# Gate and up products of a quantised feed-forward part: integer weights used as they are, the factor 1/127 applied afterwards

## The chip, the cores and the metric

The kernel runs on all 8 NeuronCores of one Trainium2 chip, each on 256 of the 2048 tokens. The cores don't talk to each other. The metric is the device time in microseconds of the slowest core; three runs of the kernel before gave 109.86, 110.04 and 110.09 us, a median of 110.04.

## The reference, cut to what matters

A multi-head latent attention (8 heads, compressed keys and values) with residual and layer norm, then a gated feed-forward part with integer weights, residual and layer norm:

```python
x = layernorm(x + attn(x))          # x: 1 x 2048 x 128
wg = w_gate.astype(f32) * (1/127)   # w_gate, w_up: int32 in -127..127, 384 x 128
wu = w_up.astype(f32) * (1/127)
wd = w_down.astype(f32) * (1/127)   # 128 x 384
gate = einsum('bsd,hd->bsh', x, wg)
up   = einsum('bsd,hd->bsh', x, wu)
h = silu(gate) * up
x = layernorm(x + einsum('bsh,dh->bsd', h, wd))
```

The feed-forward input of one core is 256 tokens by 128 features; the hidden width of 384 makes three blocks of 128 units.

## The kernel before, in words

One instruction stream is written out by hand for each engine, with semaphores between them. There is no planner: the order of the work is the order of the lines in each engine's block.

*Attention.* After the inputs are in, a loop runs over `NG` = 32 steps g, four for each of 8 heads. In a step TensorE makes the score products of four blocks of keys (lines 756 and 757), the pieces from which the row maxima of a later head come (line 720), and once a head the products of probabilities and values (lines 765 and 772) and the projection of an earlier head (line 828). ScalarE takes the exponential (line 439), VectorE the maxima of the pieces (line 474) and the sum over heads (line 521), GpSimd folds the probabilities for their row sums (lines 342 and 351). A piece has to wait until VectorE has taken the maximum of the piece two before it.

*Exact products.* TensorE's fast f32 format (`F32R`) rounds its operands. Where f32 precision is wanted, a value is split into a rounded part (hi) and the rest (lo), and hi·hi, lo·hi and hi·lo are added in PSUM: three passes in place of one. The down products and the projection use plain f32 instead, which the profile shows as two passes for each matmul.

*The feed-forward weights* arrive as int32 in `wint`: 384 columns of gate, 384 of up, 3 x 128 of down. They are prepared during attention. ScalarE multiplies all 1152 columns by `WSCALE` = 1/127 into `wffn` at step g = 5 (line 443), and at g = 9 rounds the 768 columns of gate and up into `wffn_hi` (line 447). VectorE subtracts to get `wffn_lo` at g = 14 (line 584).

*The tail.* After the last head: layer norm (VectorE's statistics, the power -0.5 on GpSimd, line 361, VectorE's normalisation, line 540), two transposes on TensorE (948), ScalarE's rounding to `x1T_hi` (462), VectorE's rest `x1T_lo` (631). Then for each of three blocks k of hidden units, gate ahead of up: three passes (lines 956, 957, 961) into a PSUM bank of their own. ScalarE takes Silu of the gate bank (465), VectorE multiplies with the up bank to `hid` (637), and TensorE adds up the down products of both token tiles (965). In TensorE's order all gate and up passes stand ahead of the first down product. VectorE adds the residual (641) and normalises again, and SyncE writes the two output tiles (283).

A warming loop of 11 matmuls on constants (line 943) stands between attention and the transposes.

Of the kernel before, what the change touches and what calls it, by code (L numbers as in the profile page):

```python
# [6 lines left out]
F32R = mybir.dt.float32r  # L7
I32 = mybir.dt.int32
BF16 = mybir.dt.bfloat16
ALU = mybir.AluOpType  # L10
ACT = mybir.ActivationFunctionType
# [5 lines left out]
def attention_ffn(nc, x, xT, latw, qw, wqr, vw, ffw, out):  # L17
# [7 lines left out]
    P = 128  # L25
    T, D = x.shape
# [8 lines left out]
    TT = T // P  # L35
# [5 lines left out]
    STEPS = KT // A  # L41
    NG = HEADS * STEPS
    STEP = [divmod(g, STEPS) for g in range(NG)]
    H = ffw.shape[1] // 3
    HT = H // P
# [5 lines left out]
    WSCALE = float(np.float32(1.0 / 127.0))  # L51
# [16 lines left out]
    Q_EARLY = 3  # L68
    PROJECT_STEP, SHIFT_STEP, ROW_STEP, QUERY_STEP = 0, 1, 2, 3

    WFFN_AT, WHI_AT, WLO_AT = STEPS + 1, 2 * STEPS + 1, 3 * STEPS + ROW_STEP

    def queries_in(g):

# [4 lines left out]
    with ctx:  # L79
        def sb(name, shape, dt=F32):  # L80
            return ctx.enter_context(nc.sbuf_tensor(name, shape, dt))
# [4 lines left out]
        def sem(name):  # L86
            return ctx.enter_context(nc.semaphore(name))
# [17 lines left out]
        vw_sb = sb("vw_sb", list(vw.shape))  # L105
        uv_sb, bv_sb, wo_sb, bo_sb = views(vw_sb, (HEADS, R), (HEADS,), (HEADS, D), (D,))
        wint = sb("wint", [P, 2 * H + HT * D], I32)
        wffn = sb("wffn", [P, 2 * H + HT * D])
        wffn_hi = sb("wffn_hi", [P, 2 * H], F32R)
        wffn_lo = sb("wffn_lo", [P, 2 * H], F32R)  # L110


        ident = sb("ident", [P, P])
# [67 lines left out]
        wqr_ok, qhi_late = sem("wqr_ok"), sem("qhi_late")  # L181
        wvo_ps, wvo_ok = sem("wvo_ps"), sem("wvo_ok")
        resid_ok = sem("resid_ok")
        wffn_ok, wffn_hi_ok, wffn_lo_ok = sem("wffn_ok"), sem("wffn_hi_ok"), sem("wffn_lo_ok")
        piece_ok, piece_max = sem("piece_ok"), sem("piece_max")
        mx_ok, shift_ok, row_ok, row_in = (sem(n) for n in ("mx_ok", "shift_ok", "row_ok", "row_in"))
        score_ok, pf_ok, pv_ok = sem("score_ok"), sem("pf_ok"), sem("pv_ok")
# [25 lines left out]
        def bank(n):  # L213

            return (score[0], score[1], mscore)[n // 2][:, (n % 2) * CH:(n % 2 + 1) * CH]
# [147 lines left out]
        @block.scalar  # L363
        def _(act):
            act.dma_start(qw_sb[:, :], qw).then_inc(in_qw, 16)
            act.dma_start(wqr_sb[:, :, :], wqr).then_inc(in_qr, 16)

            def keys_hi(c):

                act.wait_ge(k_ps, c + 1)  # L370
                nc.scalar.activation(k_hi2[:, chunk(c)], bank(c), ACT.Identity, bias=bk_sb).then_inc(khi_ok, 1)

            def keys_f(c):
                nc.scalar.activation(k_f[:, chunk(c)], bank(c)[0:FEAT, :], ACT.Identity, bias=bk_sb[0:FEAT]).then_inc(kf_ok, 1)  # L374

            def queries(hd):

                act.wait_ge(q_ps, queries_due(hd))
                nc.scalar.copy(q_hh[:, head_cols(hd)], query_ps(hd)).then_inc(qhh_ok, 1)  # L379
                if hd >= Q_EARLY:  # L380

                    nc.scalar.copy(q_hl[0:FEAT, head_cols(hd)], query_ps(hd)[0:FEAT, :]).then_inc(qhi_late, 1)


            act.wait_ge(const, CONST_ALL)
            nc.scalar.copy(ident_r[:, :], ident[:, :]).then_inc(ident_ok, 1)
            act.wait_ge(wq_ps, 1)
            wq_out = misc[0:RB, 0:HEADS * RB].rearrange("p (h c) -> p h c", h=HEADS)
            for r in range(2):
                nc.scalar.copy(wq[:, :, r, 0:R], wq_out[:, :, 0:R]).then_inc(wq_ok, 1)  # L390
            nc.scalar.copy(uw[:, :], wq_out[:, :, R]).then_inc(wq_ok, 1)

            act.wait_ge(cq_ps, 1)
            nc.scalar.activation(cq[:, :], ctx_ps[0:RB, 0:T], ACT.Identity, bias=bdq_sb[0:RB]).then_inc(cq_ok, 1)
            keys_hi(0)
            queries(0)
            keys_hi(1)
            keys_hi(2)
            keys_f(0)
            keys_hi(3)  # L400
            keys_f(1)
            queries(1)
            keys_f(2)
            keys_f(3)

            def output_weights(n):
                act.wait_ge(wvo_ps, n + 1)
                nc.scalar.copy(wvo[:, n * HEADS // 2:(n + 1) * HEADS // 2, :],
                               ctx_ps[:, :].rearrange("p (h d) -> p h d", h=HEADS // 2)).then_inc(wvo_ok, 1)

            def shift_row(hd):

                act.wait_ge(row_ok, hd + 1)
                nc.scalar.copy(q_hm[FEAT:FEAT + 1, head_cols(hd)], row_ps(hd)).then_inc(row_in, 1)

            def context(hd):

                act.wait_ge(ones_ok, hd + 1)
                nc.scalar.copy(ctx_sb[:, hd, :], ctx_ps[:, :]).then_inc(ctx_ok, 1)  # L419

            def last_context():

                act.wait_ge(pv_ok, HEADS)
                nc.scalar.copy(ctx_sb[:, HEADS - 1, 0:T], ctx_ps[:, 0:T]).then_inc(ctx_ok, 1)
                act.wait_ge(ones_ok, HEADS)
                nc.scalar.copy(ctx_sb[SUM:P, HEADS - 1, T:2 * T], sums_ps(HEADS - 1)).then_inc(sum_out, 1)

            shift_row(0)
            output_weights(0)
            act.wait_ge(val_ps, KT)  # L430
            nc.scalar.copy(vals[:, :, :], bank(2).rearrange("p (t c) -> p t c", t=KT)).then_inc(vals_ok, 1)
            for g, (hd, s) in enumerate(STEP):

                act.wait_ge(score_ok, g + 1)
                if g >= NP:

                    act.wait_ge(pv_ok, (g - NP) // STEPS + 1)
                    act.wait_ge(half_ok, g - NP + 1)
                nc.scalar.activation(p_f[g % NP][:, :], score[g % 2][:, :], ACT.Exp, scale=SCALE).then_inc(pf_ok, 1)  # L439
                if g == WFFN_AT:  # L440

                    act.wait_ge(in_ffn, 16)
                    nc.scalar.mul(wffn[:, :], wint[:, :], WSCALE).then_inc(wffn_ok, 1)
                if g == WHI_AT:

                    act.wait_ge(wffn_ok, 1)
                    nc.scalar.copy(wffn_hi[:, :], wffn[:, 0:2 * H]).then_inc(wffn_hi_ok, 1)
                if s == 1 and hd:
                    context(hd - 1)
                if g == 1:  # L450
                    queries(2)
                    output_weights(1)
                if queries_in(g) is not None:
                    queries(queries_in(g))

            nc.scalar.activation(junk[:, :], mhalf[:, 0:1], ACT.Silu)
            last_context()

            for t in range(TT):

                act.wait_ge(x1T_ps, t + 1)
                nc.scalar.copy(x1T_hi[:, t * P:(t + 1) * P], (ctx_ps, misc)[t][:, 0:P]).then_inc(x1T_ok, 1)
            for k in range(HT):
                act.wait_ge(gate_ok, k + 1)
                nc.scalar.activation(sil[:, k, :], bank(2 * k)[:, 0:T], ACT.Silu).then_inc(sil_ok, 1)

        @block.vector
        def _(dve):
# [90 lines left out]
            for g, (hd, s) in enumerate(STEP):  # L559
# [18 lines left out]
                    queries_lo(queries_in(g))  # L578
                if s == ROW_STEP and hd and hd + Q_EARLY - 1 < HEADS:
                    queries_hi(hd + Q_EARLY - 1)  # L580
                if g == WLO_AT:

                    dve.wait_ge(wffn_hi_ok, 1)
                    nc.vector.tensor_tensor(wffn_lo[:, :], wffn[:, 0:2 * H], wffn_hi[:, :],
                                            ALU.subtract).then_inc(wffn_lo_ok, 1)
                pieces = pieces_at[g][PRE[2] if g == 0 else 0:]
                if s == SHIFT_STEP and hd + 1 < HEADS:

# [44 lines left out]
            for k in range(HT):  # L633

                dve.wait_ge(sil_ok, k + 1)
                dve.wait_ge(up_ok, k + 1)
                nc.vector.tensor_tensor(hid[:, k, :], bank(2 * k + 1)[:, 0:T], sil[:, k, :], ALU.mult).then_inc(hid_ok, 1)
            for t in range(TT):

                dve.wait_ge(down_ok, t + 1)  # L640
# [4 lines left out]
        def _(pe):  # L645
# [302 lines left out]
                nc.tensor.transpose((ctx_ps, misc)[t][:, 0:P], resid[:, t, :], ident[:, :]).then_inc(x1T_ps, 1)  # L948

            pe.wait_ge(wffn_hi_ok, 1)  # L950
            pe.wait_ge(wffn_lo_ok, 1)
            pe.wait_ge(x1T_ok, TT)
            for k in range(HT):
                for off, n, done in ((0, 2 * k, gate_ok), (H, 2 * k + 1, up_ok)):
                    o, units = bank(n)[:, 0:T], slice(off + k * P, off + (k + 1) * P)
                    nc.tensor.matmul(o, wffn_hi[:, units], x1T_hi[:, :], start=True, stop=False)
                    nc.tensor.matmul(o, wffn_lo[:, units], x1T_hi[:, :], start=False, stop=False)
                    if n == 0:

                        pe.wait_ge(x1T_lo_ok, TT)  # L960
                    nc.tensor.matmul(o, wffn_hi[:, units], x1T_lo[:, :], start=False, stop=True).then_inc(done, 1)
            for k in range(HT):
                pe.wait_ge(hid_ok, k + 1)
                for t in range(TT):
                    last = nc.tensor.matmul((ctx_ps, misc)[t][:, 0:D], hid[:, k, t * P:(t + 1) * P],
                                            wffn[:, 2 * H + k * D:2 * H + (k + 1) * D], start=(k == 0), stop=(k == HT - 1))
                    if k == HT - 1:
                        last.then_inc(down_ok, 1)

# [53 lines left out]
```

## Time and profile before

| | before |
|---|---|
| median of three runs | 110.04 us (109.86 to 110.09) |
| the profiled execution, slowest core | 110.1 us |
| its span, first to last instruction (core 5) | 108.3 us |
| spans of the eight cores | 107.1 to 108.3 us |
| mean granted TensorE clock of the cores | 0.987 to 1.000 |
| TensorE, VectorE, ScalarE, GpSimd busy | 92, 62, 51, 68% |

"Busy" is the union of an engine's instructions; PEld is the load of the stationary operand, which can run beside the matmul ahead of it, and a matmul's recorded duration runs on through the array, so the distance from one start to the next tells TensorE's pace. PEclk is the granted clock as a share of 2.4 GHz. A bracket at the end of a timeline row gives the idle time of the engine ahead of the instruction and what ended it. The chain of waits follows back from the last instruction to what released it.

### The profile page before, as it was taken

How to read it: one execution, taken by the hardware profiler on the slowest of the kernel's cores; microseconds unless marked ns; L12 is line 12 of the kernel's file. 1: busy time of each engine (PE TensorE's matmuls, PEld its weight loads, DVE VectorE, ACT ScalarE, POOL GpSimd, SP SyncE). 2: the span in 40 equal slices, each digit the busy share in tenths (PEclk: the TensorE clock that was granted, in tenths of full speed). 3: DMA queues.
4: the chain of work that ended last, by engine and by line, in shares of the span. 5: the costliest groups of instructions: out<-in, count | busy, mean ns of one | idle time of the engine just before them, and what ended most of it. 6: DMA issues, size and time to landing. Idle time of an engine off the chain costs nothing.

```text
span 108.3 us, 2333 instructions; the slowest of 8 cores (107.1 to 108.3 us)
## 1 busy us (share of the span) xinstructions
PE 99.7 (92%) x873; PEld 71.5 (66%) x873; DVE 67.1 (62%) x158; ACT 55.4 (51%) x81; POOL 73.2 (68%) x86
## 2 busy tenths in 40 slices
PE   6989999999999999999999999999999999996920
PEld 2344446965795886697598679759867958563910
DVE  5202969387779579569779956965980022954451
ACT  3245572862667497277159329706635838711400
POOL 2027359709999879969969995995999999202020
PEclk9999999999999999999999999999999999999999
DMA  0899700010000000000010000001000000000001
GB/s 7 254 304 296 254 5 6 0 31 0 0 6 0 1 0 6 3 1 0 3 7 3 0 0 0 0 6 1 0 6 0 0 0 0 6 0 0 0 3 48
DMA packets 5983, 3.41 MB, mean 31 GB/s; under 512 B 4273, under 2 KB 5011, under 8 KB 5972
## 3 DMA queue, kind: packets, MB, share of 16 engines
q1 hardware_dynamic: 5784, 2.96, 10.7%
q10 hardware_dynamic: 188, 0.30, 0.9%
q8 instruction: 7, 0.11, 0.4%
q14 instruction: 4, 0.03, 0.1%
HBM read 2.88 MB, written 0.13 MB: 28 GB/s over the span
## 4 chain that ended last, share of the span: by engine, by line
PE 70%; DMA 9%; issue 8%; DVE 7%; SPq 1%; POOLq 1%; POOL 1%; DVEq 0%
PE mscore L720 16%; PE ctx_ps L765 14%; PE score L756 13%; PE score L757 12%; DMA xT_sb<-in_xT 5%; DVE mx_part L474 4%; DMA q_hm<-shift 4%; PE score L656 3%; PE misc L828 3%; PE ctx_ps L678 2%; PE misc L663 2%; PE score L670 1%; SPq L265 1%; PE mscore L772 1%; DVE shift L486 1%
## 5 line engine op out<-in xcount | busy, mean ns | idle before, releaser
L474 DVE TENSOR_REDUCE mx_part<-mscore 128x1 f32<-128x512 f32 x64 | 41.2, 685 | 15.2 <-PE mscore L720 14.6
L342 POOL TENSOR_TENSOR p_half<-p_f 128x512 f32<-128x512 f32 x30 | 38.5, 1282 | 5.3 <-ACT p_f L439 5.3
L439 ACT ACTIVATE p_f<-score 128x1024 f32<-128x1024 f32 x32 | 32.2, 1027 | 14.4 <-PE score L757 13.6
L756 PE MATMUL score<-q_hl,k_hi 128*128 128x256 f32 x128 | 32.4, 288 | 0.5 <-DMA q_hm<-shift 0.5
L757 PE MATMUL score<-q_hm,k_lo 65*128 65x256 f32 x128 | 31.8, 284 | 0.0
L756 PEld LDWEIGHTS score<-q_hl,k_hi 128*128 128x128 f32 x128 | 24.4, 191 | 2.5 <-DMA q_hm<-shift 1.0
L720 PE MATMUL mscore<-k_hi,q_hh 128*128 128x512 f32 x64 | 25.0, 440 | 0.9
L757 PEld LDWEIGHTS score<-q_hm,k_lo 65*128 65x128 f32 x128 | 24.4, 191 | 0.6
L351 POOL TENSOR_TENSOR p_fold<-p_half 128x256 f32<-128x256 f32 x30 | 22.3, 744 | 2.4
L765 PE MATMUL ctx_ps<-p_f,vals 128*32 128x256 f32 x256 | 18.9, 382 | 0.0
L720 PEld LDWEIGHTS mscore<-k_hi,q_hh 128*128 128x128 f32 x64 | 11.0, 189 | 9.3 <-issue 8.5
L765 PEld LDWEIGHTS ctx_ps<-p_f,vals 128*32 128x32 f32 x256 | 9.3, 109 | 6.3 <-DVE resid L575 0.2
L772 PE MATMUL ctx_ps<-p_fold,ones 128*32 128x256 f32 x56 | 13.2, 379 | 0.0
L419 ACT COPY ctx_sb<-ctx_ps 128x512 f32<-128x512 f32 x7 | 4.1, 587 | 14.7 <-PE ctx_ps L772 14.7
L361 POOL TENSOR_TENSOR rstd<-veps,mhalf 128x2 f32<-128x2 f32 x2 | 1.4, 702 | 11.4 <-DVE veps L536 11.4
L648 PE MATMUL mscore<-busy_w 128*128 128x512 bf16 x22 | 7.4, 506 | 1.1 <-DVE per_row L544 1.1
L493 DVE TENSOR_TENSOR q_hl<-misc,q_hh 64x256 fp32r<-64x256 f32 x8 | 3.4, 428 | 6.9 <-ACT q_hh L379 6.8
L299 POOL TENSOR_TENSOR k_lo<-k_f,k_hi 64x512 fp32r<-64x512 f32 x4 | 5.0, 1276 | 3.0 <-ACT k_f L374 3.0
L772 PEld LDWEIGHTS ctx_ps<-p_fold,ones 128*32 128x32 f32 x56 | 6.2, 110 | 0.0
L648 PEld LDWEIGHTS mscore<-busy_w 128*128 128x128 bf16 x22 | 2.5, 120 | 4.6 <-issue 2.5
L521 DVE SCALAR_TENSOR_TENSOR resid<-misc,rden,resid 128x128 f32<-128x128 f32 x14 | 4.3, 347 | 1.5 <-PE misc L828 1.3
L656 PE MATMUL score<-xT_sb,latw_sb 128*128 128x512 f32 x8 | 4.4, 631 | 0.0
(113 smaller groups left out, 95.6 us busy)
## 6 DMA issues: line engine op xcount, KB each, us to landing
xT_sb<-in_xT SPq DMA_DIRECT2D x4, 256.0 KB, 5.8
vw_sb<-in_vw SPq DMA_DIRECT2D x1, 708.0 KB, 8.6
wint<-in_ffw SPq DMA_DIRECT2D x1, 576.0 KB, 9.6
qw_sb<-in_qw ACTq DMA_DIRECT2D x1, 264.0 KB, 4.3
q_hm<-shift SPq DMA_DIRECT2D x14, 0.5 KB, 2.1
den<-ctx_sb SPq DMA_DIRECT2D x14, 0.5 KB, 2.0
resid<-in_x SPq DMA_DIRECT2D x1, 128.0 KB, 8.8
out<-resid SPq DMA_DIRECT2D x2, 64.0 KB, 1.6
```

Of the source, the lines that this page charges most:

```text
L299: nc.gpsimd.tensor_tensor(k_lo1[0:FEAT, chunk(c)], k_f[:, chunk(c)], k_hi2[0:FEAT, chunk(c)], ALU.subtract).then_inc(klo_ok, 1)
L342: nc.gpsimd.tensor_tensor(p_half[g % 4][:, :], p_f[g % NP][:, 0:2 * T], p_f[g % NP][:, 2 * T:4 * T], ALU.add).then_inc(half_ok, 1)
L351: nc.gpsimd.tensor_tensor(p_fold[g % NF][:, :], p_half[g % 4][:, 0:T], p_half[g % 4][:, T:2 * T], ALU.add).then_inc(fold_ok, 1)
L439: nc.scalar.activation(p_f[g % NP][:, :], score[g % 2][:, :], ACT.Exp, scale=SCALE).then_inc(pf_ok, 1)
L474: nc.vector.reduce_max(mx_part[:, hd * TT + t, c:c + 1], bank(4 + n % 2), AX.X).then_inc(piece_max, 1)
L648: nc.tensor.matmul(dst, busy_w[:, :], busy_w[:, 0:1].to_broadcast([P, CH]), start=True, stop=True)
L656: nc.tensor.matmul(bank(c), wk_sb, xT_sb[:, chunk(c)], start=True, stop=True).then_inc(k_ps, 1)
L720: nc.tensor.matmul(bank(4 + n % 2), q_hh[:, tile * P:(tile + 1) * P], k_hi2[:, chunk(c)], start=True, stop=True).then_inc(piece_ok, 1)
L756: nc.tensor.matmul(o, k_hi2[:, kt], q_hl[:, head_cols(hd)], start=True, stop=False)
L757: last = nc.tensor.matmul(o, k_lo1[:, kt], q_hm[:, head_cols(hd)], start=False, stop=True)
L765: return nc.tensor.matmul(ctx_ps[q * R:(q + 1) * R, 0:T], vals[:, kt, :], p_f[g % NP][:, a * T:(a + 1) * T], start=(kt < VG - 1 or kt == K ...
L772: return nc.tensor.matmul(sums_ps(STEP[g][0]), ones[:, :], p_fold[g % NF][:, :], start=(s == 0), stop=(s == STEPS - 1), skip_group_check=True)
```

## The change

The gate and up weights are whole numbers of at most 127 and are used as such: `wffn_hi` is made from `wint` directly, and `wffn_lo` with its subtraction and its pass is gone. The factor 1/127 is applied to the products: as the scale inside Silu for gate, and as a second operation in VectorE's multiplication for up. Only the down weights are still multiplied ahead. The passes of a block are ordered anew: gate hi, up hi, gate lo, up lo.

```diff
-    WFFN_AT, WHI_AT, WLO_AT = STEPS + 1, 2 * STEPS + 1, 3 * STEPS + ROW_STEP
+    WFFN_AT, WHI_AT = STEPS + 1, 2 * STEPS + 1
...
-                    nc.scalar.mul(wffn[:, :], wint[:, :], WSCALE).then_inc(wffn_ok, 1)
+                    nc.scalar.mul(wdown[:, :], wint[:, 2 * H:], WSCALE).then_inc(wffn_ok, 1)
                 if g == WHI_AT:
-                    act.wait_ge(wffn_ok, 1)
-                    nc.scalar.copy(wffn_hi[:, :], wffn[:, 0:2 * H]).then_inc(wffn_hi_ok, 1)
+                    nc.scalar.copy(wffn_hi[:, :], wint[:, 0:2 * H]).then_inc(wffn_hi_ok, 1)
...
-                nc.scalar.activation(sil[:, k, :], bank(2 * k)[:, 0:T], ACT.Silu).then_inc(sil_ok, 1)
+                nc.scalar.activation(sil[:, k, :], bank(2 * k)[:, 0:T], ACT.Silu, scale=WSCALE).then_inc(sil_ok, 1)
...
-                if g == WLO_AT:
-                    dve.wait_ge(wffn_hi_ok, 1)
-                    nc.vector.tensor_tensor(wffn_lo[:, :], wffn[:, 0:2 * H], wffn_hi[:, :],
-                                            ALU.subtract).then_inc(wffn_lo_ok, 1)
...
-                nc.vector.tensor_tensor(hid[:, k, :], bank(2 * k + 1)[:, 0:T], sil[:, k, :], ALU.mult).then_inc(hid_ok, 1)
+                nc.vector.scalar_tensor_tensor(out=hid[:, k, :], in0=bank(2 * k + 1)[:, 0:T], scalar=WSCALE, in1=sil[:, k, :],
+                                               op0=ALU.mult, op1=ALU.mult).then_inc(hid_ok, 1)
...
             pe.wait_ge(wffn_hi_ok, 1)
-            pe.wait_ge(wffn_lo_ok, 1)
+            pe.wait_ge(wffn_ok, 1)
             pe.wait_ge(x1T_ok, TT)
             for k in range(HT):
+                for off, n in ((0, 2 * k), (H, 2 * k + 1)):
+                    nc.tensor.matmul(bank(n)[:, 0:T], wffn_hi[:, off + k * P:off + (k + 1) * P], x1T_hi[:, :],
+                                     start=True, stop=False)
+                if k == 0:
+                    pe.wait_ge(x1T_lo_ok, TT)
                 for off, n, done in ((0, 2 * k, gate_ok), (H, 2 * k + 1, up_ok)):
-                    o, units = bank(n)[:, 0:T], slice(off + k * P, off + (k + 1) * P)
-                    nc.tensor.matmul(o, wffn_hi[:, units], x1T_hi[:, :], start=True, stop=False)
-                    nc.tensor.matmul(o, wffn_lo[:, units], x1T_hi[:, :], start=False, stop=False)
-                    if n == 0:
-                        pe.wait_ge(x1T_lo_ok, TT)
-                    nc.tensor.matmul(o, wffn_hi[:, units], x1T_lo[:, :], start=False, stop=True).then_inc(done, 1)
+                    nc.tensor.matmul(bank(n)[:, 0:T], wffn_hi[:, off + k * P:off + (k + 1) * P], x1T_lo[:, :],
+                                     start=False, stop=True).then_inc(done, 1)
...
-                                            wffn[:, 2 * H + k * D:2 * H + (k + 1) * D], start=(k == 0), stop=(k == HT - 1))
+                                            wdown[:, k * D:(k + 1) * D], start=(k == 0), stop=(k == HT - 1))
```

## Rows read from the trace of the kernel before

**Rows 1.** The page: share of the engines; columns: busy us, share, instructions.

```profile
PE 99.7 (92%) x873; PEld 71.5 (66%) x873; DVE 67.1 (62%) x158; ACT 55.4 (51%) x81; POOL 73.2 (68%) x86
```

**Rows 2.** The chain of waits in order of time: start us, us, engine, tile, line.

```profile
97.61 0.71 POOL rstd L361
98.32 6.39 issue
104.71 0.74 POOLq L79
```

**Rows 3.** Windows, core 5, the feed-forward stage: us, busy (count) by engine, granted clock.

```profile
99.70:103.60 3.90, 3.73 (x30) 3.57 (x30) 1.80 (x7) 1.15 (x3) 0.00 (x0) 1.00 0.01 2
```

**Rows 4.** Timeline of the feed-forward stage: start us, us, engine, line, operation, [idle before].

```profile
99.67 0.29 DVE L631 TENSOR_TENSOR x1T_lo<-misc,x1T_hi 128x128 fp32r<-128x128 f32 x1
...
100.02 0.19 PEld L961 LDWEIGHTS score<-x1T_lo,wffn_hi 128*128 128x128 f32 x1
100.10 0.31 PE L961 MATMUL score<-x1T_lo,wffn_hi 128*128 128x256 f32 x1
...
100.44 0.39 ACT L465 ACTIVATE sil<-score 128x256 f32<-128x256 f32 x1 [0.80 <-PE score L961]
...
100.87 0.42 DVE L637 TENSOR_TENSOR hid<-score,sil 128x256 f32<-128x256 f32 x1 [0.90 <-ACT sil L465]
...
101.87 0.38 ACT L465 ACTIVATE sil<-mscore 128x256 f32<-128x256 f32 x1 [0.33 <-PE mscore L961]
101.90 0.28 PE L961 MATMUL mscore<-x1T_lo,wffn_hi 128*128 128x256 f32 x1
101.90 0.31 PEld L965 LDWEIGHTS ctx_ps<-wffn,hid 128*128 128x128 f32 x2
...
102.29 0.42 DVE L637 TENSOR_TENSOR hid<-mscore,sil 128x256 f32<-128x256 f32 x1 [0.29 <-ACT sil L465]
...
102.80 0.30 PEld L965 LDWEIGHTS ctx_ps<-wffn,hid 128*128 128x128 f32 x2
...
103.33 0.29 DVE L641 TENSOR_TENSOR resid<-ctx_ps,resid 128x128 f32<-128x128 f32 x1 [0.62 <-PE ctx_ps L965]
```

**Rows 5.** Timeline of VectorE in heads 2 and 3, around line 584.

```profile
47.86 1.29 DVE L474 TENSOR_REDUCE mx_part<-mscore 128x1 f32<-128x512 f32 x2 [0.91 <-PE mscore L720]
...
56.15 0.94 DVE L584 TENSOR_TENSOR wffn_lo<-wffn,wffn_hi 128x768 fp32r<-128x768 f32 x1
57.14 1.29 DVE L474 TENSOR_REDUCE mx_part<-mscore 128x1 f32<-128x512 f32 x2
```

**Rows 6.** Timeline of TensorE: the same two pieces of heads 1, 2 and 3.

```profile
38.14 0.62 PE L720 MATMUL mscore<-k_hi,q_hh 128*128 128x512 f32 x2
...
47.42 0.62 PE L720 MATMUL mscore<-k_hi,q_hh 128*128 128x512 f32 x2
...
56.70 0.62 PE L720 MATMUL mscore<-k_hi,q_hh 128*128 128x512 f32 x2
```

**Rows 7.** Timeline of ScalarE around lines 443 and 447.

```profile
33.63 1.15 ACT L443 ACTIVATE wffn<-wint 128x1152 f32<-128x1152 int32 x1
35.82 0.59 ACT L419 COPY ctx_sb<-ctx_ps 128x512 f32<-128x512 f32 x1 [1.03 <-PE ctx_ps L772]
...
42.40 0.83 ACT L447 CAST wffn_hi<-wffn 128x768 fp32r<-128x768 f32 x1
45.09 0.59 ACT L419 COPY ctx_sb<-ctx_ps 128x512 f32<-128x512 f32 x1 [1.87 <-PE ctx_ps L772]
```

**Rows 8.** Groups by line: shapes xcount | busy us, mean ns | idle before.

```profile
L439 ACT ACTIVATE p_f<-score 128x1024 f32<-128x1024 f32 x32 | 32.2, 1027 | 14.4 <-PE score L757 13.6 <-POOL p_half L342 0.8
...
L521 DVE SCALAR_TENSOR_TENSOR resid<-misc,rden,resid 128x128 f32<-128x128 f32 x14 | 4.3, 347 | 1.5 <-PE misc L828 1.3
...
L486 DVE TENSOR_SCALAR shift<-mx,u 128x1 fp32r<-128x1 f32 x16 | 3.6, 269 | 0.4
...
L536 DVE TENSOR_SCALAR veps<-mv 128x2 f32<-128x2 f32 x2 | 0.3, 169 | 0.1
```

More of the change, by code:

```diff
@@ L107, in attention_ffn @@
         wint = sb("wint", [P, 2 * H + HT * D], I32)
-        wffn = sb("wffn", [P, 2 * H + HT * D])
+        wdown = sb("wdown", [P, HT * D])
         wffn_hi = sb("wffn_hi", [P, 2 * H], F32R)
-        wffn_lo = sb("wffn_lo", [P, 2 * H], F32R)
         ident = sb("ident", [P, P])
@@ L183, in attention_ffn @@
         resid_ok = sem("resid_ok")
-        wffn_ok, wffn_hi_ok, wffn_lo_ok = sem("wffn_ok"), sem("wffn_hi_ok"), sem("wffn_lo_ok")
+        wffn_ok, wffn_hi_ok = sem("wffn_ok"), sem("wffn_hi_ok")
         piece_ok, piece_max = sem("piece_ok"), sem("piece_max")
```

## The prediction

> **What bounds the kernel now.** I read the page first, for which engine is full; then the chain of waits, for where the end is decided; then windows and the timeline of the last ten microseconds, since the change's matmuls run there; and last the timelines of the middle, where three preparing instructions are cut or shortened. The page shows TensorE busy for 92% of the span, VectorE for 62%, ScalarE for 51% [rows 1]. That is an average. The chain of waits is no help for the stage that changes: it steps from GpSimd's first `rstd` at 98.32 over 6.39 us of "issue" to the second one [rows 2], and inside this hole lies the whole feed-forward part. So the reader has to open the hole with the timeline.
>
> There, from 99.70 to 103.60, TensorE is busy 3.73 of 3.90 us at granted clock 1.00 (its 2.4 GHz level), with 30 matmul passes [rows 3]: 18 of gate and up, then 12 of the down products (two passes for each of the six plain f32 matmuls). The third gate pass starts at 100.10 and the eighteenth at 101.90 [rows 4], 15 intervals in 1.80 us, so 0.12 us a pass. The loads of the down passes start at 101.90 (first) and 102.80 (ninth) [rows 4], 8 intervals in 0.90 us, 0.1125 each. Beside TensorE runs a second chain, gate, Silu, multiplication. The last Silu starts at 101.87, the last multiplication at 102.29 and takes 0.42 us [rows 4]. From VectorE's end to a weight load that waits for it takes 0.06 us: x1T_lo ends at 99.67 + 0.29 = 99.96, the load that needs it starts at 100.02 [rows 4]. So the last hid is usable at 102.29 + 0.42 + 0.06 = 102.77, and the load that needs it starts at 102.80. TensorE's own order ends last, but by 0.03 us only. Whatever is taken from TensorE here is worth no more than the Silu chain gives.
>
> **The change part by part.** *Six passes out of eighteen.* On TensorE alone that is 6 x 0.12 = 0.72 us: the last up pass would be through, and the first down load free, at 101.90 - 0.72 = 101.18. But the down products need hid. The first three passes stay where they are: the first two need only x1T_hi, the third waits for x1T_lo, before as after, and it closes the first gate bank in both. So the first Silu (100.44) and the first multiplication (100.87) [rows 4] don't move. The last gate bank is closed by pass 15 before and by pass 11 after (4 passes a k, gate before up): 4 x 0.12 = 0.48 us earlier. The last Silu then starts at 101.39 and the last multiplication at 101.81. The Silus are 0.48 us apart, over the 0.39 us that one takes [rows 4], so ScalarE keeps up; up's last pass is one behind gate's and is never the later input.
>
> *The order of the passes.* Now the two hi passes go to two banks and the two lo passes return to them. No row has this pattern for these operands. The nearest is the down products, which go over to the other bank after every two passes at 0.1125 us each [rows 4]. I take 0.12; ends are 0.1125 and 0.15, a guess of a quarter more, kept for the range.
>
> *The multiplication gets a factor.* A tensor_tensor of 128x256 takes 0.42 us [rows 4]. No row shows scalar_tensor_tensor at this size with a constant factor. At 128x128 with a factor for each partition it takes 347 ns [rows 8], against 0.29 us for the plain addition from PSUM [rows 4], 0.056 more. Is this the second operation or the fetch of the factor? tensor_scalar with two factors in memory takes 269 ns for one column, with a constant 169 ns for two [rows 8]: 0.05 for each fetched factor, which explains nearly all of the 0.056. So the lower end is 0.42 us. For the upper end all but the smallest fixed part (0.169) is put on the columns: (347 - 169) / 126 = 1.41 ns each, and 256 columns take 0.169 + 254 x 0.00141 = 0.53 us. I take 0.43, as the two differences agree so well.
>
> *Silu gets a scale.* Exp at L439 has one already: 1027 ns for 1024 columns [rows 8], against 0.385 for 256 in Silu; that is 0.84 ns a column and leaves 0.17 us fixed for either. Nothing to pay.
>
> *The sum at the end.* Hid 0 is usable at 100.87 + 0.43 + 0.06 = 101.36, after TensorE is free (101.18): it now waits 0.18 us. Four down loads take it to 101.81. Hid 1: its multiplication started midway between 100.87 and 102.29, at 101.58, and moves up by two passes to 101.34, usable at 101.83; four loads to 102.28. Hid 2: 101.81 + 0.43 + 0.06 = 102.30. The later is 102.30, against 102.80 before: 0.50 us gained, of the 0.72. What is late next is the chain gate, Silu, multiplication, with TensorE 0.02 behind. From there on (VectorE's addition at 103.33 and the second normalisation [rows 4, 2]) every step hangs on its predecessor and moves by the same amount, output transfers too. With the multiplication at 0.53 us, ScalarE is no longer the pace but VectorE: three in a row from 100.87 end at 102.46, usable at 102.52, gain 0.28. With 0.42 and passes of 0.1125 the gain is 0.51 plus 8 x 0.0075 = 0.57.
>
> The row says 0.12 us a pass. The Trainium skill ("TensorE: Matmul & The Clock Gate", section "Back-to-back issue gap") has an isolated warm matmul follow the last after N/2.4 + 2.5 ns, which is 0.109 for 256 columns, as an estimate; by it the last gate would move by 0.44 and the gain would be 0.46. The measured spacing is used.
>
> *wffn_lo goes from VectorE.* L584 runs 0.94 us at 56.15, and the next maximum starts at 57.14. One head earlier, without it, VectorE stood idle 0.91 us in the same place and its maximum started at 47.86 [rows 5]: 9.28 later in one case as in the next, with TensorE's piece at 38.14, 47.42 and 56.70, 9.28 apart both times [rows 6]. TensorE's piece at 56.70 is what the maximum waits for anyway. So the subtraction fills a gap to its rim and costs 0.00; it never was late. Without it VectorE waits there. The bounds: 0 from these rows, 0.94 if the rows deceived.
>
> *ScalarE's multiplication shrinks* from 1152 to 384 columns: 768 x 0.84 ns = 0.64 us of its 1.15. Behind it stands the copy of the context, for which ScalarE waits 1.03 us more for TensorE [rows 7]. The conversion to wffn_hi keeps 768 columns, now reads integers and loses a wait satisfied long ago; 1.87 us of idle time follow it [rows 7], so even at double its 0.83 us it is covered. Both at nothing; a gain is excluded by the same idle times. TensorE's wait for wffn_lo becomes one for wdown, ready 65 us earlier. Nothing is moved past a DMA queue, and no transfer changes.
>
> Against the profiled execution, 110.1 us (108.3 of span and 1.8 around it), this gives 109.6. The median of the three runs is 110.04, 0.06 lower; from it 110.04 - 0.50 = 109.54.
>
> **The rivals.** (a) *The new order of passes costs what it saves.* If going from bank to bank stretches a pass to 0.15 us, the eight intervals from the third to the eleventh pass last 1.20 instead of 12 x 0.12 = 1.44, and the gain is 0.26; at 0.18 it is nil. About 109.9. For it: no row has the pattern. Against: the down products change banks at 0.1125.
>
> (b) *The middle pays too.* If VectorE's 0.94 us came off, 108.6. Against it stand the equal periods [rows 6]; for it only that VectorE is busy up to the very rim there.
>
> (c) *Slower: TensorE's clock falls before the down products.* The change takes six busy passes and adds 0.18 us of waiting just ahead of them. The granted clock is 1.00 throughout now [rows 3]. At the lower level the 12 down passes would take twice 12 x 0.1125, 1.35 us more, less the 0.50: 110.9. It decides from the point where the stage's lesser activity is noticed before its last load; as soon as three of the twelve passes ran slow (0.34) most of the gain would be gone. The Trainium skill's same page (section "What's actually happening") says that the clock follows how busy the array has recently been, which is this rival's mechanism. Against: the stage stays busy but for 0.2 us.
>
> (d) *The factor is dear.* At its upper bound 109.76; this is still faster and belongs to the forecast's range.
>
> **How the numbers follow.** Forecast with (d): 0.80, its own range 109.4 to 109.8. (a): 0.10. (b): 0.05. (c): 0.05. About 0.2%, 0.22 us, is what a measurement can tell from no change, so faster means below 109.82. The forecast gives nearly all of its 0.80, (b) 0.05 and (a) a fifth of its share: 0.85 faster, 0.10 same, 0.05 slower. The range runs from 109.30 (gain 0.57 and 0.15 of scatter between runs) to 109.85, and leaves out (b), (c) and the rest of (a).
>
> **What would show it.** In the profile after: 12 passes between x1T_hi's end and the first down load, 0.12 apart; three Silus 0.48 apart, of unchanged 0.385; multiplications of 0.42 to 0.45; down products that wait for VectorE instead of following at once; the ninth down load some 2.70 us after the third gate pass became 2.20; in the middle a 0.9 us wait of VectorE in head 3 and a period of still 9.28. A multiplication near 0.53, a granted clock under 1.00 before the last down pass, passes over 0.13 apart, or a shorter head 3 would prove a step wrong.

## The result, and the profile after

| | before | changed |
|---|---|---|
| median | 109.96 us (6 runs, 109.83 to 110.09) | 109.50 us (6 runs, 109.36 to 111.79) |
| ratio of the two | | 0.9961, 95% interval 0.9944 to 0.9977 |
| profiled execution / its span | 110.1 / 108.3 us | 109.74 / 108.0 us |
| from first to second normalisation, each of 8 cores | 7.11 to 7.12 us | 6.58 to 6.60 us |

The kernel is 0.43 us faster (0.25 to 0.62 by the interval). The forecast was 0.50 us and 109.54 us. Slow runs, over 1.5% above the fastest of their kernel, are left out of every ratio: 111.79 us here (without it the median is 109.47), and below 117.21 us of the kernel without warming and 115.65 and 119.47 us of the kernel before.

The last line of the table is the sharpest measure here. It is taken in the traces, core by core, from the start of VectorE's first normalisation to the start of its second, and holds the feed-forward stage with the statistics of the second normalisation. It is free of the start-up, which differs by some tenths of a microsecond from core to core and from run to run. It fell by 0.51 to 0.53 us on every core, 0.52 between the medians. In the timeline of VectorE before (core 5), columns as in [rows 4], the two ends are these:

```profile
98.35 0.60 DVE L540 TENSOR_SCALAR resid<-resid,mv,rstd 128x128 f32<-128x128 f32 x2 [0.82 <-POOL rstd L361]
...
105.47 0.60 DVE L540 TENSOR_SCALAR resid<-resid,mv,rstd 128x128 f32<-128x128 f32 x2 [0.81 <-POOL rstd L361]
```

And here is the whole stage in the changed kernel, on core 7, its slowest. "x2" joins two neighbouring instructions of one line:

```profile
98.53 0.60 DVE L538 TENSOR_SCALAR resid<-resid,mv,rstd 128x128 f32<-128x128 f32 x2 [0.82 <-POOL rstd L360]
...
100.19 0.30 PEld L955 LDWEIGHTS score<-x1T_lo,wffn_hi 128*128 128x128 f32 x2
100.27 0.42 PE L955 MATMUL score<-x1T_lo,wffn_hi 128*128 128x256 f32 x2
...
100.61 0.85 ACT L463 ACTIVATE sil<-score 128x256 f32<-128x256 f32 x2 [0.80 <-PE score L955]
...
101.03 0.89 DVE L630 SCALAR_TENSOR_TENSOR hid<-score,sil 128x256 f32<-128x256 f32 x2 [0.90 <-ACT sil L463]
...
101.24 0.40 PE L955 MATMUL mscore<-x1T_lo,wffn_hi 128*128 128x256 f32 x2
101.51 0.30 PEld L960 LDWEIGHTS ctx_ps<-wdown,hid 128*128 128x128 f32 x2
...
101.56 0.38 ACT L463 ACTIVATE sil<-mscore 128x256 f32<-128x256 f32 x1
...
101.98 0.42 DVE L630 SCALAR_TENSOR_TENSOR hid<-mscore,sil 128x256 f32<-128x256 f32 x1
101.98 0.30 PEld L960 LDWEIGHTS ctx_ps<-wdown,hid 128*128 128x128 f32 x2
...
102.45 0.30 PEld L960 LDWEIGHTS ctx_ps<-wdown,hid 128*128 128x128 f32 x2
...
102.98 0.29 DVE L635 TENSOR_TENSOR resid<-ctx_ps,resid 128x128 f32<-128x128 f32 x1 [0.58 <-PE ctx_ps L960]
...
105.12 0.60 DVE L538 TENSOR_SCALAR resid<-resid,mv,rstd 128x128 f32<-128x128 f32 x2 [0.81 <-POOL rstd L360]
```

Set beside [rows 4], from the third gate pass (100.10 before, 100.27 now): the first Silu comes 0.34 us later in both, the first multiplication 0.77 and 0.76. The last Silu came 1.77 us later and now comes 1.29 us later, 0.48 less. The ninth down load came after 2.70 and now comes after 2.18, 0.52 less. From it to VectorE's addition it is 0.53 in both. The three blocks of down products began at intervals of 0.45 with no gap before; now each begins when its hid is ready, at 101.51, 101.98 and 102.45, 0.47 apart like the Silus. For the last, 101.98 + 0.42 is 102.40, and the load starts 0.05 later.

TensorE's windows over this stage, columns as in [rows 3]: 24 passes where there were 30, and the clock granted in full (1.00, its 2.4 GHz level).

```profile
99.80:103.30 3.50, 3.21 (x24) 2.97 (x24) 1.93 (x7) 1.17 (x4) 0.00 (x0) 1.00 0.01 2
```

The middle, timelines of VectorE and ScalarE, to be read against [rows 5] and [rows 7]:

```profile
48.02 1.29 DVE L472 TENSOR_REDUCE mx_part<-mscore 128x1 f32<-128x512 f32 x2 [0.91 <-PE mscore L714]
...
57.32 1.29 DVE L472 TENSOR_REDUCE mx_part<-mscore 128x1 f32<-128x512 f32 x2 [0.91 <-PE mscore L714]
```

```profile
33.79 0.51 ACT L442 ACTIVATE wdown<-wint 128x384 f32<-128x384 int32 x1
35.98 0.59 ACT L418 COPY ctx_sb<-ctx_ps 128x512 f32<-128x512 f32 x1 [1.68 <-PE ctx_ps L766]
...
42.56 0.82 ACT L445 CAST wffn_hi<-wint 128x768 fp32r<-128x768 int32 x1
```

Where the 0.94 us subtraction stood, VectorE now waits 0.91 us for TensorE. The maxima of heads 2 and 3 are 9.30 us apart here (48.02 and 57.32), against 9.28 before; on the other seven cores of the changed kernel it is 9.28 or 9.29. ScalarE's multiplication is shorter by 0.64 us and its wait behind it longer by 0.65 (1.03 to 1.68). What was cut there turned into waiting, nearly one for one.

### The profile page after: what moved, and what is told of

It is laid out like the page before. It is cut to its first block, busy times and chain, and to the rows that moved or that the text cites. A ratio compares the mean times of both kernels' runs of the same rounds, so it can differ in the third digit from the quotient of the medians.

```text
span 108.0 us, 2320 instructions; the slowest of 8 cores (106.7 to 108.0 us)
## 1 busy us (share of the span) xinstructions
PE 98.9 (92%) x867; PEld 70.8 (66%) x867; DVE 66.3 (61%) x157; ACT 54.7 (51%) x81; POOL 73.2 (68%) x86
## 4 chain that ended last, share of the span: by engine, by line
PE 70%; DMA 9%; issue 7%; DVE 7%; SPq 1%; POOLq 1%; POOL 1%; DVEq 0%
PE mscore L714 16%; PE ctx_ps L759 14%; PE score L750 13%; PE score L751 13%; DMA xT_sb<-in_xT 5%; DVE mx_part L472 4%; DMA q_hm<-shift 4%; PE score L650 3%; PE misc L822 3%; PE ctx_ps L672 2%; PE misc L657 2%; PE score L664 1%; SPq L264 1%; PE mscore L766 1%; DVE shift L484 1%
```

## The experiments

Eight kernels, with 6 to 12 runs each (4 without warming). The kernel before ran beside each, the changed kernel did not, so its row is to be compared by the ratio and the interval. In the text "interval" means the time from first to second normalisation (median of the eight cores in the trace): 7.12 us before, 6.60 changed.

| kernel | median, us | ratio to before (95%) | interval, us |
|---|---|---|---|
| changed | 109.50 | 0.9961 (0.9944 to 0.9977) | 6.60 |
| bank by bank | 109.52 | 0.9951 (0.9935 to 0.9967) | 6.59 |
| factor in the down weights | 109.52 | 0.9948 (0.9931 to 0.9965) | 6.59 |
| subtraction back | 109.48 | 0.9944 (0.9925 to 0.9963) | 6.59 |
| third pass back | 110.19 | 1.0018 (0.9997 to 1.0038) | 7.12 |
| halves | 109.40 | 0.9942 (0.9922 to 0.9961) | 6.42 |
| gates first | 109.48 | 0.9950 (0.9934 to 0.9966) | 6.58 |
| halves and gates first | 109.26 | 0.9932 (0.9916 to 0.9948) | 6.40 |
| no warming | 111.78 | 1.0160 (1.0130 to 1.0189) | 8.71 |

The kernel before had a median of 109.96 beside the changed one, 110.06 beside the first four variants (the next section's) and 110.00 beside the last four. A ratio's interval reaches about 0.2 us to either side. So the device times can't confirm an expectation of 0.05 us; where one is judged below, the interval in the traces does it, which lies within 0.03 us on all cores of a kernel (not without warming).

### Which part of the change carries the gain

**The third pass comes back.** All other parts of the change stay: the scale in Silu, the factor in the multiplication, ScalarE's short instruction. The lines below stand in place of the changed kernel's loop over its passes, which they remove.

```diff
+                if g == 3 * STEPS + ROW_STEP:
+                    dve.wait_ge(wffn_hi_ok, 1)
+                    nc.vector.tensor_tensor(wffn_lo[:, :], wint[:, 0:2 * H], wffn_hi[:, :], ALU.subtract).then_inc(wffn_lo_ok, 1)
...
+                for off, n, done in ((0, 2 * k, gate_ok), (H, 2 * k + 1, up_ok)):
+                    o, units = bank(n)[:, 0:T], slice(off + k * P, off + (k + 1) * P)
+                    nc.tensor.matmul(o, wffn_hi[:, units], x1T_hi[:, :], start=True, stop=False)
+                    nc.tensor.matmul(o, wffn_lo[:, units], x1T_hi[:, :], start=False, stop=False)
+                    if n == 0:
+                        pe.wait_ge(x1T_lo_ok, TT)
+                    nc.tensor.matmul(o, wffn_hi[:, units], x1T_lo[:, :], start=False, stop=True).then_inc(done, 1)
```

Expected:

> The subtraction and the six passes with wffn_lo back, in the order before; the values of wffn_lo are now all zero, since the integers are exact. Scale in Silu, factor in the multiplication and the short ScalarE multiplication stay. Theory: the passes carry the whole gain, so the time is that of the kernel before within 0.05 us (0.43 to 0.5 slower than the changed kernel), not 0.72 slower as TensorE's own sum would have it; from third gate pass to ninth down load 2.70 us. Rival (some of the gain came from ScalarE's shorter instruction): 0.1 us or more under the kernel before.

Measured: 110.19 us, ratio 1.0018 with 1 inside the interval, and in the traces the 7.12 us of before (7.10 to 7.12 on the cores). Its timeline, from the third gate pass:

```profile
100.14 0.31 PE L959 MATMUL score<-x1T_lo,wffn_hi 128*128 128x256 f32 x1
...
102.31 0.42 DVE L634 SCALAR_TENSOR_TENSOR hid<-mscore,sil 128x256 f32<-128x256 f32 x1 [0.28 <-ACT sil L464]
...
102.83 0.30 PEld L963 LDWEIGHTS ctx_ps<-wdown,hid 128*128 128x128 f32 x2
```

From pass to ninth load it is 2.69 us, as before (2.70), with the new form of the multiplication in it. So the six passes carry the whole gain. And they carry 0.52 us, not the 0.72 that TensorE's own sum would promise.

**The subtraction comes back**, the first hunk of the diff above without its semaphore, its result used by nobody. Expected:

> The changed kernel with VectorE's subtraction of 128x768 at step 14 again, its result used by nobody. Theory (it filled a gap while VectorE waits for TensorE): the time of the changed kernel within 0.05 us, head 3 as long as its neighbours, 9.28 us. Rival (part of the gain came from the middle): 0.1 us or more slower, and a longer head 3.

Measured: ratio 0.9944, interval 6.59, no worse than the changed kernel. VectorE's timeline:

```profile
47.81 1.29 DVE L473 TENSOR_REDUCE mx_part<-mscore 128x1 f32<-128x512 f32 x2 [0.91 <-PE mscore L718]
...
56.11 0.94 DVE L582 TENSOR_TENSOR wffn_lo<-wint,wffn_hi 128x768 fp32r<-128x768 int32 x1
57.09 1.29 DVE L473 TENSOR_REDUCE mx_part<-mscore 128x1 f32<-128x512 f32 x2
```

The maximum comes 9.28 us after its counterpart of the head before, as in [rows 5], and no sooner without the subtraction (9.28 to 9.30). Rival (b), a gain in the middle, falls.

**The factor moves out of the multiplication.**

```diff
-                    nc.scalar.mul(wdown[:, :], wint[:, 2 * H:], WSCALE).then_inc(wffn_ok, 1)
+                    nc.scalar.mul(wdown[:, :], wint[:, 2 * H:], WSCALE * WSCALE).then_inc(wffn_ok, 1)
...
-                nc.vector.scalar_tensor_tensor(out=hid[:, k, :], in0=bank(2 * k + 1)[:, 0:T], scalar=WSCALE, in1=sil[:, k, :],
-                                               op0=ALU.mult, op1=ALU.mult).then_inc(hid_ok, 1)
+                nc.vector.tensor_tensor(hid[:, k, :], bank(2 * k + 1)[:, 0:T], sil[:, k, :], ALU.mult).then_inc(hid_ok, 1)
```

Expected:

> The changed kernel with a plain tensor_tensor for hid again; up's factor is folded into the down weights (1/127 squared there). Theory: the constant factor in VectorE's multiplication is free, both forms take 0.42 us, so the time is that of the changed kernel within 0.05 us. Rival (the second operation costs up to 0.1 us each): multiplications shorter by 0.05 to 0.1 us and an end earlier by as much, 0.05 to 0.1 us.

Measured: ratio 0.9948, interval 6.59. The plain form in its timeline:

```profile
101.50 0.42 DVE L630 TENSOR_TENSOR hid<-mscore,sil 128x256 f32<-128x256 f32 x1
```

0.42 us, as the form with the factor in the changed kernel. The constant factor is free.

**The order of the passes goes back to bank by bank.**

```diff
-                for off, n in ((0, 2 * k), (H, 2 * k + 1)):
+                for off, n, done in ((0, 2 * k, gate_ok), (H, 2 * k + 1, up_ok)):
                     nc.tensor.matmul(bank(n)[:, 0:T], wffn_hi[:, off + k * P:off + (k + 1) * P], x1T_hi[:, :],
                                      start=True, stop=False)
-                if k == 0:
-                    pe.wait_ge(x1T_lo_ok, TT)
-                for off, n, done in ((0, 2 * k, gate_ok), (H, 2 * k + 1, up_ok)):
+                    if n == 0:
+                        pe.wait_ge(x1T_lo_ok, TT)
```

Expected:

> The changed kernel with the passes bank by bank again (gate hi, gate lo, up hi, up lo), still without the wffn_lo passes. Theory (the chain last gate pass, Silu, multiplication, last down products sets the end): the second pass now waits for x1T_lo, starts at the same moment as the third did, and from there to the last gate pass it is 8 intervals of 0.12 us in either order; so within 0.05 us of the changed kernel, 0.43 us under the kernel before (ratio 0.996). Rival (the new order itself gave or cost something, by going from bank to bank or by the filled wait): 0.1 us or more away from the changed kernel, and a spacing other than 0.12 in the trace.

Measured: ratio 0.9951, interval 6.59. Its timeline around the second pass:

```profile
99.72 0.19 PEld L949 LDWEIGHTS score<-x1T_hi,wffn_hi 128*128 128x128 f32 x1 [0.61 <-issue]
...
99.99 0.19 PEld L953 LDWEIGHTS score<-x1T_lo,wffn_hi 128*128 128x128 f32 x1
...
101.04 0.28 PE L953 MATMUL mscore<-x1T_lo,wffn_hi 128*128 128x256 f32 x1
```

The second load waits for x1T_lo, 0.27 us after the first. The last gate pass (the tenth) starts 1.05 us after that load. In the changed kernel the third pass's load stood at 100.19, and the last gate pass came at 101.24, 1.05 us after the load too. The new order fills the wait with up's first pass, but that pass is not one the end waits for. Rival (a), a dearer pass, falls with it: 0.97 us for eight intervals in the changed kernel is 0.121 each, against 0.12.

### Where the other 0.2 us went

**Halves.** If each block of down products waits for hid, a hid that is ready sooner must help, with the same work on TensorE.

```diff
-                nc.scalar.activation(sil[:, k, :], bank(2 * k)[:, 0:T], ACT.Silu, scale=WSCALE).then_inc(sil_ok, 1)
+                for t in range(TT):
+                    nc.scalar.activation(sil[:, k, t * P:(t + 1) * P], bank(2 * k)[:, t * P:(t + 1) * P], ACT.Silu, scale=WSCALE).then_inc(sil_ok, 1)
...
-                dve.wait_ge(sil_ok, k + 1)
...
-                nc.vector.scalar_tensor_tensor(out=hid[:, k, :], in0=bank(2 * k + 1)[:, 0:T], scalar=WSCALE, in1=sil[:, k, :],
-                                               op0=ALU.mult, op1=ALU.mult).then_inc(hid_ok, 1)
+                for t in range(TT):
+                    half = slice(t * P, (t + 1) * P)
+                    dve.wait_ge(sil_ok, k * TT + t + 1)
+                    nc.vector.scalar_tensor_tensor(out=hid[:, k, half], in0=bank(2 * k + 1)[:, half], scalar=WSCALE, in1=sil[:, k, half],
+                                                   op0=ALU.mult, op1=ALU.mult).then_inc(hid_ok, 1)
...
-                pe.wait_ge(hid_ok, k + 1)
                 for t in range(TT):
+                    pe.wait_ge(hid_ok, k * TT + t + 1)
```

Expected:

> The changed kernel with Silu and multiplication in halves of 128 tokens, each down product waiting for its own half only. Theory (the end hangs on hid's way from bank to bank, TensorE waits 0.15 to 0.2 us ahead of the down products and 0.02 to 0.03 between them): hid of the first half is ready 0.24 us sooner, TensorE starts the down products as soon as it is through with up (0.15 us sooner), and is then the bound: 0.15 to 0.2 us faster than the changed kernel (ratio to before about 0.994). Rival (TensorE's passes alone set the time, or the second instruction's fixed cost eats it): no gain or slower, up to 0.1 us.

Measured: interval 6.42 (6.41 to 6.43 on the cores), 0.18 us less than changed. The ratio, 0.9942, agrees in direction, but its own interval overlaps with that of the changed kernel: the traces show this gain, the device times don't yet.

```profile
101.22 0.40 PE L958 MATMUL mscore<-x1T_lo,wffn_hi 128*128 128x256 f32 x2
101.33 0.31 PEld L963 LDWEIGHTS ctx_ps<-wdown,hid 128*128 128x128 f32 x2
...
102.25 0.30 PEld L963 LDWEIGHTS ctx_ps<-wdown,hid 128*128 128x128 f32 x2
```

The first down load now follows on the last gate and up pass, 0.11 us after the start of the last pair of lo passes, where the changed kernel had 0.27 (101.24 to 101.51): a wait of 0.16 us. The eight intervals to the ninth load take 0.92, near TensorE's own 0.90.

**Gates first.** Gate 1 and gate 2 move ahead of the up passes that nobody needs yet. The list below takes the place of the loop over the blocks; 0 stands for a hi pass, 1 for a lo pass.

```diff
+            hidden = [("g", 0, 0), ("u", 0, 0), ("g", 0, 1), ("g", 1, 0), ("g", 1, 1), ("u", 0, 1),
+                      ("g", 2, 0), ("g", 2, 1), ("u", 1, 0), ("u", 1, 1), ("u", 2, 0), ("u", 2, 1)]
+            for n, (what, k, lo) in enumerate(hidden):
+                if n == 2:
+                    pe.wait_ge(x1T_lo_ok, TT)
...
```

Expected:

> The changed kernel with gate 1 and gate 2 moved ahead of the later up passes (order g0 u0 g0 g1 g1 u0 g2 g2 u1 u1 u2 u2). Theory: hid 2 is ready some 0.2 us sooner, but the down products start no sooner (hid 0 is where it was) and TensorE needs 12 x 0.1125 us for them from there, so only the small waits between them go: 0.03 to 0.05 us faster than the changed kernel, hardly measurable. Rival (the last Silu alone decides): 0.2 us faster.

Measured: interval 6.58, 0.02 less than changed.

```profile
100.79 0.39 ACT L463 ACTIVATE sil<-mscore 128x256 f32<-128x256 f32 x1
...
101.11 0.30 PEld L960 LDWEIGHTS ctx_ps<-wdown,hid 128*128 128x128 f32 x2
...
102.02 0.30 PEld L960 LDWEIGHTS ctx_ps<-wdown,hid 128*128 128x128 f32 x2
```

The third gate pass is at 99.86 here. The last Silu comes 0.93 us after it, where it came 1.29 after in the changed kernel, 0.36 sooner. But the first down load is where it was (1.25 after, as against 1.24), and eight loads later it is 0.91 further. From the first down load on TensorE is full (0.11 us a load), and the first load waits for the *first* hid, not the last. That wait holds most of the missing 0.2 us: 0.16 ahead of the first block of down products, and 0.02 ahead of each of the next two, which started 0.47 apart where TensorE needs 0.45.

**Both.** Expected:

> Both edits, halves and gates first. Theory: TensorE is the bound already with halves, so it is like the kernel with halves alone, within 0.05 us. Rival (both chains still wait for each other): 0.05 to 0.15 us faster than halves alone.

Measured: interval 6.40, 0.02 less than halves alone, ratio 0.9932 (0.9916 to 0.9948). It has the lowest median of all, 109.26 us. That is 0.14 us under halves alone, where the rival expected 0.05 to 0.15; but the two ratios' intervals overlap widely, and in the traces it is 0.02.

```profile
100.97 0.28 PE L956 MATMUL mscore<-x1T_lo,wffn_hi 128*128 128x256 f32 x1
100.97 0.30 PEld L963 LDWEIGHTS ctx_ps<-wdown,hid 128*128 128x128 f32 x2
...
101.87 0.30 PEld L963 LDWEIGHTS ctx_ps<-wdown,hid 128*128 128x128 f32 x2
```

The down products follow with no gap, and the eight intervals take 0.90, as in [rows 4] before. 7.12 - 6.40 is 0.72 us: the six passes are now worth what they cost on TensorE.

### The price of the clock

**No warming.** `WARM_NORM` goes from 11 to 0, nothing else. Expected:

> The changed kernel without the 11 warming matmuls ahead of the transposes, to price the rival of a falling clock. If the granted clock falls to 1.2 GHz before the end of the down products, the passes go to twice 0.12 and 0.1125 us and the time rises by 1 to 2.5 us; if it holds at 1.00 to the end, the time is the changed kernel's and the margin for the clock is wider than the 11 matmuls.

Measured: 111.78 us, ratio 1.016, interval 8.71 (7.76 to 8.99 on the cores). The windows of core 1, columns as in [rows 3], show TensorE without any work from 96 to 98, and the granted clock at its lower level, 1.2 GHz, after that:

```profile
94.00:96.00 2.00, 1.58 (x10) 1.04 (x8) 0.84 (x5) 0.46 (x2) 0.00 (x0) 1.00 0.00 0
96.00:98.00 2.00, 0.00 (x0) 0.00 (x0) 1.21 (x7) 0.00 (x0) 0.67 (x1) 1.00 0.00 0
98.00:100.00 2.00, 1.08 (x3) 0.74 (x4) 1.15 (x4) 0.52 (x2) 0.04 (x1) 0.51 0.00 0
100.00:102.00 2.00, 2.00 (x11) 2.00 (x11) 0.49 (x2) 0.77 (x2) 0.00 (x0) 0.50 0.00 0
```

In the timeline of the same core the passes come 0.21 us apart, and so do the loads of the down passes (eight intervals in 1.70):

```profile
98.47 0.48 PE L942 MATMUL ctx_ps<-ident,resid 128*128 128x128 f32 x1 [2.89 <-DVE resid L538]
...
100.22 0.63 PE L955 MATMUL score<-x1T_lo,wffn_hi 128*128 128x256 f32 x2
...
100.64 0.63 PE L949 MATMUL score<-x1T_hi,wffn_hi 128*128 128x256 f32 x2
...
102.14 0.54 PEld L960 LDWEIGHTS ctx_ps<-wdown,hid 128*128 128x128 f32 x2
...
103.84 0.55 PEld L960 LDWEIGHTS ctx_ps<-wdown,hid 128*128 128x128 f32 x2
```

So a lower clock has a real price here: 2.11 us between the medians of the cores, after TensorE had stood idle for 2.89 us ahead of the transposes (0.39 with the warming matmuls). On core 1 the interval is 2.34 us longer than the changed kernel's 6.59 on the same core, and it is lost all along: 0.68 from the third gate pass to the first down load (1.92 against 1.24 in the changed kernel's timeline above), 0.76 over the eight intervals to the ninth (1.70 against 0.94), the rest in the transposes, the first passes and the last. On cores 5 and 7 the clock falls later (0.86 and 1.00 from 98 to 100, at most 0.67 on the others), and the interval is 7.76 and 7.98. The 0.2 us of waits that the change itself brought did not set it off: from 98.00 to 103.60 the granted clock is 1.00 on all eight cores in the changed kernel and in halves, gates first and both. Behind 103.60 it is lower on some cores, with no work left for TensorE, as on some cores of the kernel before.

## Why the prediction was right, and where it was not

*What bounds the stage.* Right: TensorE's order ended last before, by 0.03 us only, and the way gate, Silu, multiplication, down product took over. "Third pass back" and "halves" show it from both sides: put the passes back and the whole gain is lost; shorten the way to hid and 0.18 of the missing 0.20 us comes.

*Removed passes, 0.72 on TensorE and 0.48 at the last Silu.* Right: 0.48 in the trace after.

*Distance of the passes.* Taken as 0.12, measured 0.121. The Trainium skill's figure ("TensorE: Matmul & The Clock Gate", section "Back-to-back issue gap"), an estimate of 0.109 for 256 columns, stands for an isolated matmul and would have given a gain of 0.46. Here each matmul has a weight load of its own, and the trace has 0.12; that the load makes the difference was not tested.

*The multiplication.* Taken as 0.43 between 0.42 and 0.53, measured 0.42. The reading of two small differences as the fetch of factors, with nothing for the second operation, held: in "halves" the 128x128 form with the constant factor takes 0.28 to 0.29 us, like the plain addition, where the one with a factor for each partition takes 0.347 [rows 8]. The 0.01 too much for the multiplication and the lags between engines, 0.05 rather than 0.06 at the last load, leave the interval 0.02 shorter than forecast.

*The sum.* 0.50 forecast from the path, 0.52 in the traces, 0.43 (0.25 to 0.62) in the device times. The 0.09 between trace and device time lies within the interval of the device times. The upper end of the range is drawn a little too far: 0.57 follows the Silu chain alone, but with the multiplication at 0.42 hid 0 is usable at 101.35, and TensorE's eight intervals of 0.1125 end at 102.25, a gain of 0.55.

*Costs at nothing.* Subtraction, ScalarE's multiplication, conversion, Silu's scale: all right. The times cut from the first two reappeared as waits (0.94 as 0.91, 0.64 as 0.65), the conversion takes 0.82 us against 0.83, and a Silu 0.38 to 0.39 as before.

*The rivals.* (a) and (b) fell; the "about 109.9" of (a) lies between its own two cases, 109.78 for passes of 0.15 and 110.04 for passes of 0.18. (c) did not come true, and its size holds only for a clock that falls right at the down products: the term counted those 12 passes at twice 0.1125, 1.35 us. At the lower clock they came 0.21 apart, 1.9 times as far, and in the run without warming the transposes and the gate and up passes were slow as well, 2.11 us together. A clock that falls is not to be priced for the part one has in mind, but from the point where it falls. That does not touch the forecast, as it never fell.

*Left too coarse.* The prediction named the chain gate, Silu, multiplication as what is late next, with TensorE only 0.02 us behind. That is true of the end and hides why TensorE is late as well: the first hid makes it wait, 0.18 us in the prediction's sum and 0.16 in the trace, and it has nothing else to do meanwhile. "Gates first" moved the last Silu by 0.36 us and gained 0.02; the place to improve was at the start of the down products.

## What to carry to other kernels

A pass removed from the busiest engine was worth only the distance to the next chain; work out both, from the first instruction that stays in place to the last that moves. When one engine must wait for the first piece of another's result, cut that first piece smaller before reordering the rest. Preparatory work on another engine that ended in front of a wait cost nothing here, and its removal gave nothing: look at the wait behind it.

## What the runs showed of the hardware

A scalar_tensor_tensor of 128x256 with a constant factor, one operand in PSUM, takes the 0.42 us of a plain tensor_tensor. With a factor for each partition, fetched from memory, the 128x128 form takes 0.056 more than a plain addition [rows 8, 4]. With the constant factor the 128x128 form takes no more than that addition ("halves"; shortest, median and longest in ns):

```profile
L633 DVE SCALAR_TENSOR_TENSOR hid<-score,sil x4: 281/286/292, 101.0 to 101.6; 128x128 f32<-128x128 f32 x4
```

Two multiplications of 128 columns in a row cost little more than one of 256. The pair of halves ran from 101.91 for 0.49 us, where the whole took 0.42:

```profile
101.91 0.49 DVE L633 SCALAR_TENSOR_TENSOR hid<-mscore,sil 128x128 f32<-128x128 f32 x2
```

At the lower clock the down passes (128 columns, plain f32) came 0.21 us apart, just as the gate and up passes of 256 columns in `F32R`; at the full clock it was 0.1125 and 0.12.
